# Attention over two batches at once, and the state space's gate product and residual on other engines

### Which function is being tuned?

```python
def _L0_attn_ref(x, W_qkv, W_out):
    y = jnp.einsum('bsh,oh->bso', x, W_qkv).reshape(*x.shape, 3)
    q, k, v = (y[..., 0], y[..., 1], y[..., 2])
    scores = jnp.einsum('bqh,bkh->bqk', q, k) * scale
    attn = jax.nn.softmax(scores, axis=-1)
    ctx = jnp.einsum('bqk,bkh->bqh', attn, v)
    return jnp.einsum('bsh,oh->bso', ctx, W_out)
...
def _reference_tuple_inner(hidden_states, norm_w, W_in, conv_w, W_x, W_dt, b_dt, A_log, D_param, W_out):
    residual = hidden_states
    ...
    y, h_last = _selective_scan(x_act, delta, A, Bm, Cm, D_param)
    y = y * _silu(z)
    out = jnp.einsum('ble,ed->bld', y, W_out)
    return (residual + out, h_last)
...
x = _layernorm(x + _L0_attn_ref(x, L0_attn_W_qkv, L0_attn_W_out), axis=-1)
x = _layernorm(x + _L0_ffn_ref(x, ...), axis=-1)
x = _layernorm(x + _L1_attn_ref(x, ...), axis=-1)
x = _layernorm(x + _L1_ffn_ref(x, ...), axis=-1)
```

### What does the change do?

In attention the score tiles of batch b+1 are interleaved with the transposes and context tiles of batch b; projections are made two batches ahead, and the router's pieces stand between them. The row maxima and exponentials follow the same order. In the state space the gate product of sequences 0 to 2 leaves VectorE: ScalarE copies the sum from PSUM, GpSimd multiplies it. Their doubled residual leaves VectorE too: TensorE adds it into the projection with a matrix that is twice the identity, and ScalarE copies the sum out. Sequence 3 keeps both on VectorE.

```diff
@@ TensorE @@
+            def turn_xb(b):
 
                 pe.wait_ge(xb_loaded, b * 16 + 16)
+                if b > 0:
+                    pe.wait_ge(v_set, b)
                 for q in range(QT):
                     last = tr(ps[:, 6, q * P:(q + 1) * P], xb[:, q, :], ident[:, :])
                 last.then_inc(xbT_ps, 1)
...
+            def scores(b, q):
+                if q == 0:
+                    pe.wait_ge(qmT_set, b + 1)
+                mm_(bank(q), qmT[:, q * P:(q + 1) * P], xbT, start=True, stop=True).then_inc(scores_ps, 1)
...
+            def attend(b):
                 pe.wait_ge(v_set, b + 1)
...
+                if b < NB - 1:
+                    for q in range(QT):
+                        turn(b, q)
+                        scores(b + 1, q)
+                        context(b, q)
+                else:
+                    turn(b, 0)
+                    for q in range(QT):
+                        if q + 1 < QT:
+                            turn(b, q + 1)
+                        context(b, q)
+                more = b + 2 < NB
+                if more:
+                    turn_xb(b + 2)
+                if b > 0:
+                    turn_rows(0, b - 1)
+                if more:
+                    query(b + 2)
+                    values(b + 2)
+                if b > 0:
+                    score_rows(0, b - 1)
...
             def project_out(b):
+                if b < NB - 1:
+                    pe.wait_ge(two, 1)
+                    pe.wait_ge(*layer_out[0].at(b + 1))
                 pe.wait_ge(yg_set, b + 1)
...
                 for q in range(QT):
+                    if b < NB - 1:
+                        mm_(ps[:, LOOSE[1], q * P:(q + 1) * P], twice[:, :], x_tile(b * QT + q), start=True, stop=False)
                     for h in range(EH):
                         last = mm_(ps[:, LOOSE[1], q * P:(q + 1) * P], yg[:, h, q * P:(q + 1) * P], w_out[:, h, :],
-                                   start=(h == 0), stop=(h == EH - 1))
+                                   start=(h == 0 and b == NB - 1), stop=(h == EH - 1))
...
             def add_skip(b):
                 if b > 0:
-                    pe.wait_ge(yg_set, b)
+                    pe.wait_ge(y_taken, b)
@@ ScalarE @@
+            def attend(b):
                 for q in range(QT):
                     act.wait_ge(pT_ps, b * QT + (q + 1))
                     cp(pT[q % 2], bank(7)).then_inc(pT_set, 1)
-                if not first:
+                    if b < NB - 1:
+                        soften(b + 1, q)
+                if b + 2 < NB:
+                    take_xbT(b + 2)
+                if b > 0:
                     router(0, b - 1)
+                if b + 2 < NB:
+                    take_values(b + 2)
...
+            def take_sum(b):
+                act.wait_ge(y_sum, b * NS + NS)
+                if b > 0:
+                    act.wait_ge(o_ps, b)
+                cp(yg, ps[:, 6:8, :]).then_inc(y_taken, 1)
+
+            def take_rows(b):
+                act.wait_ge(o_ps, b + 1)
+                cp(pre[:, :, :], tiles(bank(LOOSE[1]))).then_inc(o_added, 1)
...
+                    if after and j == 1:
+                        take_sum(b - 1)
+                    if after and j == 4:
+                        take_rows(b - 1)
@@ VectorE @@
+            def attend(b):
+                dve.wait_ge(probs_set, b * QT + QT)
+                link(V.reciprocal(rinv, rs))
+                if b < NB - 1:
+                    row_max(b + 1)
                 dve.wait_ge(ctx_ps, b * QT + QT)
...
                 last.then_inc(ctx_added, 1)
+                if b + 2 < NB:
+                    take_qm(b + 2)
...
+            def row_stats(b):
+                dve.wait_ge(o_added, b + 1)
+                norm_stats(lambda ins: ins.then_inc(stats_set[1].sem, 1))
...
-                        if after and j == 1:
-                            gate_sum(b - 1)
-                        if after and j == 4:
-                            add_residual(b - 1)
+                        if after and j == 5:
+                            row_stats(b - 1)
@@ GpSimd @@
+            def gate_sum(b):
+                pool.wait_ge(y_taken, b + 1)
+                pool.wait_ge(zs_set, b * EH + EH)
+                G.tensor_tensor(yg, yg, zs[b % 2], ALU.mult).then_inc(yg_set, 1)
...
-                    if j == 4 and b > 0:
+                    if j == 1 and b > 0:
+                        gate_sum(b - 1)
+                    if j == 5 and b > 0:
                         inverse_std(1, b - 1)
```

More of the change, by code:

```diff
@@ L221, in build @@
         d_diag = [wq, wk]
+        twice = wqk
         ps = ctx.enter_context(nc.psum_tensor("ps", [P, 8, 512], F32))
@@ L305, in build @@
         dbu_set = sem("dbu_set"); st_set = sem("st_set"); hc_set = sem("hc_set"); y_sum = sem("y_sum")
-        yg_set = sem("yg_set"); o_ps = sem("o_ps"); o_added = sem("o_added")
+        two = sem("two"); y_taken = sem("y_taken"); yg_set = sem("yg_set"); o_ps = sem("o_ps"); o_added = sem("o_added")
         block = ctx.enter_context(nc.Block())
@@ L417, in _ @@
             pe.wait_ge(w_set, 2)
-            def project(b):
+            def turn_xb(b):
                 pe.wait_ge(xb_loaded, b * 16 + 16)
+                if b > 0:
+                    pe.wait_ge(v_set, b)
                 for q in range(QT):
@@ L424, in project, with query, values @@
                 last.then_inc(xbT_ps, 1)
+            def query(b):
                 pe.wait_ge(xbT_set, b + 1)
                 mm_(bank(5), wqk[:, :], xbT, start=True, stop=True).then_inc(qm_ps, 1)
+            def values(b):
                 for q in range(QT):
@@ L429, in project @@
                 last.then_inc(v_ps, 1)
+            def scores(b, q):
+                if q == 0:
+                    pe.wait_ge(qmT_set, b + 1)
+                mm_(bank(q), qmT[:, q * P:(q + 1) * P], xbT, start=True, stop=True).then_inc(scores_ps, 1)
             def turn_rows(l, b):
                 pe.wait_ge(*normed_set[l].at(b + 1))
+                pe.wait_ge(pT_set, min(b + 2, NB) * QT)
                 for q in range(QT):
-                    last = tr(ps[:, 5, q * P:(q + 1) * P], normed[:, q, :], ident[:, :])
+                    last = tr(ps[:, 7, q * P:(q + 1) * P], normed[:, q, :], ident[:, :])
                 last.then_inc(nT_ps[l].sem, 1)
@@ L438, in score_rows @@
                 pe.wait_ge(*nT_set[l].at(b + 1))
+                pe.wait_ge(qmT_set, min(b + 4, NB))
+                if b > 0:
+                    pe.wait_ge(*logits_set[l].at(b))
                 for q in range(QT):
-                    last = mm_(ps[:, 6, q * NE:(q + 1) * NE], nT_all[:, b * S + q * P:b * S + (q + 1) * P], gate[l][:, :],
+                    last = mm_(ps[:, 5, q * NE:(q + 1) * NE], nT_all[:, b * S + q * P:b * S + (q + 1) * P], gate[l][:, :],
                                start=True, stop=True)
                 last.then_inc(logit_ps[l].sem, 1)
[L443 to L447, removed]
             def shared_up(l, b, blocks=range(HB)):
@@ L473, in shared_down @@
                 last.then_inc(sy_ps[l].sem, 1)
[L475 to L478, removed]
-                pe.wait_ge(v_set, b + 1)
[L480 to L504, removed]
-                if not first:
-                    router(0, b - 1)
@@ L508, in _, with turn @@
-            project(0)
-            attend(0, True, False)
+            def turn(b, q):
+                pe.wait_ge(probs_set, b * QT + (q + 1))
+                if q > 0 or b > 0:
+                    pe.wait_ge(pT_set, b * QT + q)
+                if q == 0 and b >= 2:
+                    pe.wait_ge(*nT_set[0].at(b - 1))
+                for k in range(QT):
+                    last = tr(ps[:, 7, k * P:(k + 1) * P], probs[:, q, k * P:(k + 1) * P], ident[:, :])
+                last.then_inc(pT_ps, 1)
@@ new lines, in context @@
+            def context(b, q):
+                pe.wait_ge(pT_set, b * QT + (q + 1))
+                if q == 0 and b > 0:
+                    pe.wait_ge(ctx_added, b)
+                for k in range(QT):
+                    last = mm_(ps[:, 4, q * P:(q + 1) * P], pT[q % 2][:, k * P:(k + 1) * P],
+                               tile_of(v_all, b * QT + k), start=(k == 0), stop=(k == QT - 1))
+                last.then_inc(ctx_ps, 1)
+            def attend(b):
+                pe.wait_ge(v_set, b + 1)
+                if b < NB - 1:
[19 more added lines that the diff above has]
+                    score_rows(0, b - 1)
@@ L510, in _ @@
+            turn_xb(0)
+            query(0)
+            values(0)
+            for q in range(QT):
+                scores(0, q)
+            turn_xb(1)
+            query(1)
+            values(1)
             pe.wait_ge(ld_gate, 32)
-            for b in range(1, NB - 1):
-                attend(b, False, False)
-            attend(NB - 1, False, True)
+            for b in range(NB):
+                attend(b)
             pe.wait_ge(ld_f0, 32)
@@ L523, in moe @@
```

(57 more changed lines are left out.)

### Where does the old version spend its time?

One profiled execution on the slowest core, in us unless ns is written; L12 is line 12 of the kernel. 1 busy time (PEld: TensorE's weight loads), 2 busy tenths in 40 slices (PEclk: granted clock), 3 DMA queues, 4 the chain that ended last, 5 costly groups with the idle time before them and its releaser, 6 DMA issues.

```text
span 699.9 us, 8641 instructions
## 1 busy us (share of the span) xinstructions
PE 570.3 (81%) x2522; PEld 342.4 (49%) x2522; DVE 416.6 (60%) x716; ACT 347.4 (50%) x619; POOL 387.5 (55%) x303
## 2 busy tenths in 40 slices
PE   6888898999996388689659867667796999999973
PEld 3666466777673143244224323222454666666642
DVE  2344691111118699999899989999495323232245
ACT  3444344555542858756954784342342434444433
POOL 1011317777740267976895797666447465765342
PEclk9999899999998789999999998899999999999997
DMA  3514001111229733343453444341001011111042
GB/s 105 171 43 165 18 4 50 51 48 52 46 65 342 266 116 133 141 149 124 112 180 127 139 143 151 120 161 65 16 0 31 31 38 35 43 40 35 22 120 60
DMA packets 35147, 65.77 MB, mean 94 GB/s; under 512 B 6111, under 2 KB 23207, under 8 KB 34464
## 3 DMA queue, kind: packets, MB, share of 16 engines
q1 hardware_dynamic: 29824, 51.19, 21.6%
q0 software_dynamic: 4992, 9.32, 4.9%
q10 hardware_dynamic: 288, 4.72, 1.8%
HBM read 57.60 MB, written 8.52 MB: 94 GB/s over the span
## 4 chain that ended last, share of the span: by engine, by line
PE 45%; DVE 26%; ACT 12%; issue 9%; POOL 5%; DMA 3%; SPq 0%; POOLq 0%; DVEq 0%; ACTq 0%
PE ps L587 10%; PE ps L604 9%; DVE wide L1352 8%; PE ps L589 5%; PE ps L596 5%; DVE w L1352 4%; PE ps L704 4%; PE ps L649 3%; ACT work L968 3%; DVE ps L1345 3%; ACT rows L968 2%; DMA rows<-xn_rows,source 1%; DVE work L1189 1%; PE ps L581 1%; POOL y_choice L1527 1%
## 5 line engine op out<-in xcount | busy, mean ns | idle before, releaser
L1521 POOL DMA_INDIRECT rows<-xn_rows,source x78 | 75.8, 972 | 44.0 <-DVE dest L1204 20.8
L1352 DVE TENSOR_TENSOR_SCAN wide<-work,ps 128x1024 f32<-128x1024 f32 x43 | 98.2, 2284 | 1.3
L704 PE MATMUL ps<-wide,ident 128*128 128x512 f32 x128 | 71.4, 688 | 25.7 <-POOL wide L1494 25.7
L704 PE MATMUL ps<-w,ident 128*128 128x512 f32 x128 | 64.7, 630 | 26.2 <-POOL w L1494 26.2
L1345 DVE TENSOR_TENSOR ps<-ps,w 128x1024 f32<-128x1024 f32 x64 | 78.9, 1233 | 9.9 <-DMA w<-bc_rows 3.2
L968 ACT ACTIVATE work<-work,a_neg 128x512 f32<-128x512 f32 x86 | 56.8, 711 | 42.1 <-DVE wide L1352 40.6
L1230 DVE TENSOR_TENSOR wide<-wide,ps 128x512 f32<-128x512 f32 x39 | 26.8, 687 | 82.9 <-ACT wide L855 82.9
L1225 DVE COPY xT<-ps 128x128 f32<-128x128 f32 x78 | 22.7, 291 | 85.5 <-PE ps L581 81.2
L1494 POOL TENSOR_TENSOR wide<-wide,w 128x1024 f32<-128x1024 f32 x22 | 51.8, 2356 | 35.7 <-DVE wide L1352 35.5
L1494 POOL TENSOR_TENSOR w<-wide,w 128x1024 f32<-128x1024 f32 x21 | 49.5, 2359 | 18.0 <-DVE wide L1352 17.9
L596 PEld LDWEIGHTS ps<-ident,wide 128*128 128x128 f32 x312 | 38.8, 141 | 41.6 <-issue 39.0
(11 more groups left out here) (239 smaller groups left out, 1119.2 us busy)
## 6 DMA issues: line engine op xcount, KB each, us to landing
w<-bc_rows SPq DMA_DIRECT2D x64, 512.0 KB, 3.7
w<-in_w ACTq DMA_DIRECT2D x2, 2304.0 KB, 9.2
w<-y_choice SPq DMA_DIRECT2D x16, 256.0 KB, 3.6
wg<-in_wg SPq DMA_DIRECT2D x1, 2304.0 KB, 10.9
wu<-in_wu SPq DMA_DIRECT2D x1, 2304.0 KB, 15.9
wd<-in_wd SPq DMA_DIRECT2D x1, 2304.0 KB, 20.9
rows<-xn_rows,source POOLq DMA_INDIRECT x78, 2.5
work<-in_x SPq DMA_DIRECT2D x4, 256.0 KB, 3.1
```

What stands on the lines that cost most here:

```text
L704: last = mm_(bank(6 + h), ident[:, :], hc[j % 4][:, h, :], start=False, stop=(j == NS - 1))
L1352: V.tensor_tensor_scan(st[n % 3].rearrange("p h t -> p (h t)"), dA[n % 3].rearrange("p h t -> p (h t)"), dbu.rearrange("p h t -> p (h t)") ...
L1521: G.indirect_dma_start(out=xin[i % RING][:, :], out_offset=None, in_=xn_rows, in_offset=bass.IndirectOffsetOnAxis(ap=source[:, i:i + 1], a ...
```

### What were the times without the change?

| | |
|---|---|
| median of 3 runs | 705.61 us (702.76 to 706.59) |
| profiled execution | 701.65 us, span 699.9 us |
| busy share of the span | TensorE 81%, VectorE 60%, GpSimd 55%, ScalarE 50% |
| attention, 15 to 70 us | TensorE busy 45.7 us of 55; granted clock 0.89 in 55 to 70, 1.00 before |
| state space, 260 to 470 us | VectorE busy 199 us of 210, TensorE 160, GpSimd 160, ScalarE 134 |
| first wait of VectorE in sequence 1's states | 2.09 us, at state 12, for a B and C row |

### What did the forecast say?

Attention was taken as bound by TensorE's own order, state-space sequences 1 and 2 by the chain from output projection to state 12's row. 705.6 - 7.2 (attention) + 3.3 (state space, 5.6 - 2.3) = 701.7 us; predicted 701.5, range 696 to 706.

### What happened to the run time?

Run time went up by 1.2%.

The changed kernel took 712.92 us (median of 10 runs, 711.33 to 713.79) against 705.52 us before (700.14 to 706.59, 10 runs): the ratio is 1.0119, with a 95% interval from 1.0095 to 1.0143. It is 7.4 us slower, where 701.5 us was forecast. The profiled execution took 712.16 us, with a span of 710.4 us. The trace of the kernel before is of a run of 701.65 us, 3.9 us under that kernel's median, so the two traces differ by 10.5 us where the medians differ by 7.4.

The account below looks back on a forecast made before the run.

Parts of the forecast that it names:

- which path sets the end: State space, sequences 1 and 2: the chain from output projection to state 12's row load ends last, not VectorE.
- the price of the late projection: State space: projection 1.9 us later for GpSimd's products, plus 0.9 us for four more matmul pairs: 2.8 us, twice.
- a way to the other side: Attention, paced by maximum, exponential and copy, gives only 3 us; the later chain costs 4.5 us in both sequences: about 709 us.
- the gain in sequence 3: State space, sequence 3, with nothing to prepare: VectorE's savings of 2.3 us count only there.
- The wait of 0.35 us: State space, VectorE: wait of the 1.23 us product, counted as saved within the 2.3 us for each of three sequences.
- what attention gives back: Attention, TensorE: 9.4 us of waits for ScalarE's copies, 3.5 kept, 1.3 added for the last batch: 7.2 us less.
- a full clock in the last batch: Attention's last batch: TensorE, which idled for the softmax and then ran at a lower clock, gives 1.3 us back.

### Why was the prediction wrong?

**The measured outcome, and its main cause.** The change made the kernel 7.4 us slower (712.92 against 705.52 us). The main cause is the gate product's new way over ScalarE and GpSimd. TensorE works in program order, and its output projection now waits 2.3 us for it; behind that wait the granted clock falls to 1.2 GHz for most of the projection. With the gate product alone put back on VectorE the kernel took 705.12 us, 7.8 us less, and its projection took 2.70 us at full clock in place of 4.55. What stays are 2.6 us for the doubled residual on TensorE, against 2.9 us that the new attention gains. Against the forecast of 701.5 us both halves fell short: attention gave 2.9 us of the 7.2 forecast, and the state space cost 10.4 us (712.92 against 702.48 us with the new attention alone) where 3.3 were forecast.

**The state space, term by term.** These are the lengths of the sequences in the traces of the kernels that take the change's parts in one after the other:

| kernel | time | seq. 1 | seq. 2 | seq. 3 |
|---|---|---|---|---|
| new attention alone | 702.48 | 63.24 | 62.71 | 57.70 |
| and the residual on TensorE | 705.12 | 64.18 | 64.18 | 57.13 |
| and the gate product on GpSimd, wait filled with two spare matmuls | 708.89 | 66.75 | 66.68 | 56.13 |
| and the wait empty: the changed kernel | 712.92 | 68.71 | 68.35 | 56.14 |

The residual's move with its four added matmuls (eight passes on TensorE) cost 0.9 us in sequence 1 and 1.5 in sequence 2, the late gate product 2.5 us in each, and the clock 2.0 and 1.7 us. Of the 1.5 us, 0.9 stand on TensorE, and the other 0.6 are the transfer of the row for state 12, which took 5.1 us in place of 4.5; what made it longer was not tried. Over the three sequences that is 1.8 for the residual (0.94 + 1.47 - 0.57), 4.1 for the gate product (2.57 + 2.50 - 1.00) and 3.6 for the clock.

**Right: which path sets the end.** The forecast held that sequences 1 and 2 are not bound by VectorE, although it is busy 95% of the stage, but by TensorE's unbroken row from the output projection through the convolution and ScalarE's step size and norm to the load of the row for state 12; work taken off VectorE would count in sequence 3 alone, and both sequences would get longer. They did, and VectorE's wait for that row rose from 2.09 to 3.83 us. In the changed kernel ScalarE's queue in sequence 1 also held the decays back, since they stand behind the later convolution and step size: the scans of states 7 and 9 waited 2.3 and 2.9 us for them. These waits come ahead of state 12, where VectorE waits for the row all the same.

**Wrong: the price of the late projection.** The forecast added 1.9 us of lateness and 0.9 us of matmuls, 2.8 us for each sequence, and priced the projection at the full clock of the trace before, where no wait of this length stood ahead of it. (By its own readings the lateness is 313.7 - 311.88 = 1.8 us.) The measured growth was 4.9 and 5.6 us. Counted from state 0, the projection started 2.0 and 2.4 us later, a little over the 1.9; the added matmuls took their 0.9 us; and the step that was left out is the clock. The changed kernel's projection has a granted clock of 0.63 over 4.6 us. A kernel with two spare matmuls in that wait settles it: same operands, same late product, clock 1.00, projection 2.8 us, kernel 4.0 us faster. The Trainium skill, "TensorE: Matmul & The Clock Gate", section "What's actually happening", says that a gate lets through half of TensorE's 2.4 GHz when it has lately been idle and all of it again after activity. By that rule a wait on TensorE can be paid for twice, and here the traces agree, with twice the time for each pass behind the wait (0.21 us against 0.11). The forecast did name a way to the other side, with attention giving 3 us and the chain costing 4.5 us in both sequences, 709 us in all; that was nearer on both counts, but it gave no cause for the 4.5.

**Wrong: the gain in sequence 3.** There VectorE was to win 2.3 us: 1.23 of the product, 0.35 of its wait and 0.68 of the residual. It won 1.6 us between the two traces. The wait of 0.35 us was read in sequence 1; in sequence 3 the product started without a wait. The product itself held up the next scan by only 1.0 us of its 1.23 (57.13 against 56.13 us), as its record overlaps those of its neighbours, and the residual gave 0.6 (57.70 against 57.13 us).

**Wrong: what attention gives back.** The forecast kept 3.5 us of TensorE's 9.4 us of waits, gave 1.3 us for a full clock in the last batch and came to 7.2 us. The last norm came 3.3 us earlier in the changed kernel's trace, and the new attention alone made the kernel 2.9 us faster. The clock did rise, from 0.89 to 1.00 between 55 and 70 us, and the waits that were to shrink did so to 4.1 us, 0.6 more than was said. But VectorE's order was read only within a tile. Between two batches it holds the norm of one batch, with 1.44 us of waiting for GpSimd and 1.11 us of work, ahead of the first row maximum of the next but one. TensorE, ScalarE and VectorE now work on the same batch's scores at once, so this delay reaches TensorE: 2.4 us in one batch and 1.4 in the next, ahead of a context tile. With that one maximum moved ahead of the norm these waits vanished and the kernel took 698.90 us, 3.6 us less than with the new attention alone. Most of the forecast's loss of 7.2 - 3.3 = 3.9 us is that, by size.

**Given back later.** Attention's lead is smaller at each later stage of the traces. In the changed kernel it is 3.3 us at the last norm, 1.8 at the end of the routing and 0.7 at the start of the states; with the new attention alone it is 2.7, 2.7 and 0.2 us. In the routing TensorE comes early to a block that it also has to do there, and waits 3.43 us for the router's last scores, which VectorE takes only behind the selection for the first twelve tiles. Behind that wait the block took 5.46 us at a granted clock of 0.50 in the changed kernel, and 4.29 us at 0.65 with the new attention alone, whose code there is the same; the kernel before waited 1.51 us and took 4.44 us. The rest goes in the first blocks of the mixture of experts. Over the 10 us behind the routing's end the granted clock is 1.00 in the kernel before and 0.83 in the changed one:

```profile
102.33:112.33 10.00, 7.31 (x28) 3.53 (x26) 3.34 (x10) 4.35 (x9) 7.36 (x8) 1.00 0.19 45
100.49:110.49 10.00, 7.39 (x20) 3.32 (x19) 3.34 (x10) 3.60 (x7) 7.37 (x8) 0.83 0.19 45
```

From the eighth block on the two keep one pace, 0.7 us apart. That the clock took the lead away is argued from these rows; no run holds it constant there.

**Left open.** The trace of the kernel before is a run 3.9 us under its median, and at its end the trace with the new attention alone is 1.6 us longer, although its median is 2.9 us shorter. So the gain of 2.9 us rests on the medians (interval 1.2 to 4.0 us), and no trace shows where it arises. The last part of the kernel, behind the states, is the same code in all six kernels and took between 214.0 and 217.5 us in their traces. A term read from the kernels' times is uncertain by 1.4 to 2.5 us either way, by their 95% intervals. The sequences' lengths are steadier: three traces with the same code in the state space gave 63.78, 63.24 and 63.34 us for sequence 1, and 62.73, 62.71 and 63.02 us for sequence 2.

### What carries over to other kernels?

Before work is moved off a busy engine, follow the chain to see who waits for the moved piece: here an in-order TensorE with no slack paid the longer route in full, and then again in clock for what it ran next. When an engine's own order is rearranged to overlap two batches, read the order of the other engines across the boundary of a batch too, since a norm that waits for a third engine can stand ahead of the first piece of the next batch. A wait on TensorE that can't be removed may cost less once harmless matmuls fill it; here two of them gave back 4.0 us.

### What did the runs show of the hardware?

A single wait of 2.26 us ahead of a burst was followed by a granted clock of 0.63 over the next 4.6 us, while waits of about 1 us in the same stage (0.86 us with spare matmuls in the wait) left it at 1.00. The length of the wait alone does not tell: in the same stage a wait of 1.67 us was followed by 1.00 over the next 6.8 us (sequence 2 of the changed kernel), and in the routing of the kernel before a wait of 1.51 us was followed by 0.62 over 4.3 us.

Between traces of kernels with the same code up to there the first score tiles took from 3.60 to 4.84 us, a difference of 1.2 us that has nothing to do with the code. The granted clock in the rows of that stretch is 1.00 in all of them, so near the kernel's start it does not tell slow passes from fast ones.
